# Gated cross-attention with a mixture of experts: V projection spread over the slots of a step, K halves in slots 0 and 1

## The diff under test

The K halves' slots go from (0, 3) to (0, 1), the residue `kr` on VectorE from slot 7 to slot 4. The three tiles of the V projection go from the end of the step into slots 10, 12 and 14 on PE, each behind the slot's scores and row score, and so do ScalarE's three copies of them, each behind the slot's exponential (slot 14: behind the context split).

```diff
-K_AT, X_AT, Q_AT, SUM_AT, DIV_AT, ATT_AT, OUT_AT, KR_AT = (0, 3), 5, 7, 2, 3, 6, 8, 7
+K_AT, X_AT, Q_AT, SUM_AT, DIV_AT, ATT_AT, OUT_AT, KR_AT = (0, 1), 5, 7, 2, 3, 6, 8, 4
+V_AT = (10, 12, 14)
...
+            def evict_v(b, t):
+                act.wait_ge(v_mm, NT * b.n + t + 1)
+                wait(act, pv_mm, UNITS * (b.n - 2))
+                nc.scalar.activation(vs[0:keys(t), b.buf, t, :, 0:D],
+                                     psum[0:keys(t), (D2, D1, D2)[t], 0:E].rearrange("p (h d) -> p h d", h=H),
+                                     ACT.Copy).then_inc(v_ready, 1)
...
                     if bl is not None and i == (K_AT[1] + 1 if at_start(bl) else SPLIT_AT) and not at_end(bl):
                         context_hi(bl + 1)
+                    if bv is not None and i in V_AT:
+                        evict_v(bv, V_AT.index(i))
...
-                if bv is not None:
-                    for t in range(NT):
-                        act.wait_ge(v_mm, NT * bv.n + t + 1)
-                        wait(act, pv_mm, UNITS * (bv.n - 2))
-                        nc.scalar.activation(vs[0:keys(t), bv.buf, t, :, 0:D],
-                                             psum[0:keys(t), (D2, D1, D2)[t], 0:E].rearrange("p (h d) -> p h d", h=H),
-                                             ACT.Copy).then_inc(v_ready, 1)
...
                             times_v(be, u)
+                    if bv is not None and i in V_AT:
+                        v_proj(bv, V_AT.index(i))
...
                 if bm is not None:
                     max_transpose(bm)
-                if bv is not None:
-                    for t in range(NT):
-                        v_proj(bv, t)
```

## The program it belongs to

```python
Q = (layernorm(x) @ Wq + bq); K = (ctx @ Wk + bk); V = (ctx @ Wv + bv)      # split in 16 heads
attn = softmax(einsum('bhqd,bhkd->bhqk', Q, K) / sqrt(16))
x = x + tanh(g_xattn) * ((attn @ V) @ Wo + bo)
h = layernorm(x)
topk_idx, topk_w = _route(h)          # 2 of 8 experts, sigmoid, grouped
routed = einsum('tei,ehi,te->th', relu(h @ up)**2, down, cw)
shared = relu(h @ shared_up.T)**2 @ shared_down.T
x = x + tanh(g_ffn) * (routed + shared)
```

## Baseline

| what | before |
|---|---|
| time, median of 3 (lowest to highest) | 809.51 us (808.37 to 813.83) |
| the profiled execution: time, span | 812.14 us, 810.3 us |
| busy share PE / DVE / ACT / POOL | 91% / 68% / 63% / 49% |
| busy of 15.0 us at 300 to 315 us: PE / DVE / ACT / POOL | 14.30 / 10.60 / 10.50 / 8.30 us |
| granted TensorE clock there | 1.00 |
| busy share of the DMA engines there | 0.83 |
| `vs` copy of ScalarE (L616), 96 times | 385 ns each |
| `qs<-mrow` transfer, issue to landing, min/median/max | 1.6/2.2/5.3 us |

### One profiled run, no edit

How to read it: one execution, slowest core, us unless ns; L and a number is a source line. 1 busy time by engine, 2 the same in 40 slices (tenths; PEclk the granted TensorE clock), 3 DMA queues, 4 the chain that set the end, 5 groups by cost and what they waited for, 6 DMA issues and landing times.

```text
span 810.3 us, 24665 instructions
## 1 busy us (share of the span) xinstructions
PE 737.3 (91%) x8306; PEld 636.1 (78%) x8306; DVE 548.9 (68%) x1351; ACT 511.7 (63%) x1185; POOL 400.8 (49%) x451
## 2 busy tenths in 40 slices
PE   3689699999999999989999999978889999999997
PEld 3567588878878888877878787757788898989996
DVE  2466467766776776777677676665685958677675
ACT  3355567766776766667676766565565666575663
POOL 7454455554555555455555545212454546464543
PEclk8789899999999999999999999997999999999999
DMA  5999978887988888798788988600010110101000
GB/s 149 179 180 261 193 158 182 183 192 164 187 186 160 192 176 184 175 173 195 152 191 171 189 178 165 150 12 26 6 40 2 46 37 17 53 0 52 0 27 26
DMA packets 93617, 101.48 MB, mean 125 GB/s; under 512 B 35384, under 2 KB 86912, under 8 KB 90496
## 3 DMA queue, kind: packets, MB, share of 16 engines
q1 hardware_dynamic: 93572, 100.89, 57.0%
HBM read 71.39 MB, written 29.21 MB: 124 GB/s over the span
## 4 chain that ended last, share of the span: by engine, by line
PE 63%; DVE 17%; issue 6%; DMA 5%; ACT 4%; SPq 3%; POOL 2%; ACTq 0%; DVEq 0%; POOLq 0%
PE psum L987 9%; PE psum L1101 8%; PE psum L924 7%; PE psum L1087 7%; PE psum L907 7%; PE psum L974 7%; PE psum L963 7%; DVE negmax L710 5%; DMA qs<-mrow 4%; PE psum L1015 3%; PE psum L945 3%; ACT probs L557 3%; DVE probs L866 2%; PE psum L1074 1%; PE psum L997 1%
## 5 line engine op out<-in xcount | busy, mean ns | idle before, releaser
L710 DVE TENSOR_REDUCE negmax<-psum 100x1 f32<-100x361 f32 x512 | 257.3, 528 | 115.0 <-PE psum L907 112.7
L557 ACT ACTIVATE probs<-psum 128x400 f32<-128x400 f32 x384 | 180.4, 510 | 50.6 <-PE psum L974 48.1
L907 PE MATMUL psum<-ks,qs 96*100 96x361 bf16 x512 | 164.2, 332 | 17.8 <-DVE negmax L710 11.1
L512 POOL TENSOR_TENSOR sq_lo<-sq,sq_hi 128x512 fp32r<-128x512 f32 (+2 forms) x84 | 99.0, 1180 | 110.4 <-ACT sq_hi L659 110.4
L974 PE MATMUL psum<-qs,ks 98*128 98x100 bf16 x1536 | 133.9, 209 | 16.6 <-ACT probs L557 7.7
L974 PEld LDWEIGHTS psum<-qs,ks 98*128 98x128 bf16 x1536 | 99.6, 99 | 55.7 <-ACT probs L557 25.5
L866 DVE SCALAR_TENSOR_TENSOR probs<-psum,cw,probs 128x256 f32<-128x256 f32 x200 | 83.4, 476 | 55.9 <-PE psum L1101 55.4
L654 ACT ACTIVATE probs<-psum 128x512 f32<-128x512 f32 (+2 forms) x84 | 46.4, 553 | 73.5 <-PE psum L1087 73.2
L907 PEld LDWEIGHTS psum<-ks,qs 96*100 96x100 bf16 x512 | 63.8, 125 | 35.8 <-DVE negmax L710 29.2
L1101 PE MATMUL psum<-down_hi,sq_hi 128*128 128x256 f32 x300 | 85.9, 286 | 6.3 <-DVE probs L866 2.5
L464 POOL TENSOR_TENSOR ctx_lo<-ctx_raw,ctx_hi 128x722 fp32r<-128x722 f32 x31 | 49.5, 1596 | 72.5 <-ACT ctx_hi L539 72.5
(11 more groups left out here) (129 smaller groups left out, 1732.5 us busy)
## 6 DMA issues: line engine op xcount, KB each, us to landing
kscr<-kp SPq DMA_DIRECT2D x32, 541.5 KB, 6.6
ks<-kscr SPq DMA_DIRECT2D x32, 541.5 KB, 6.8
ctx_raw<-in_ctx_t SPq DMA_DIRECT2D x32, 361.0 KB, 3.4
ks<-kscr SPq DMA_DIRECT2D x32, 361.0 KB, 7.8
qs<-qscr SPq DMA_DIRECT2D x192, 50.0 KB, 7.1
ks<-kscr SPq DMA_DIRECT2D x32, 180.5 KB, 8.8
qscr<-qp SPq DMA_DIRECT2D x32, 150.0 KB, 5.6
xl<-in_x SPq DMA_DIRECT2D x32, 100.0 KB
```

Source lines behind the costliest of these rows:

```text
L512: nc.gpsimd.tensor_tensor(sq_lo[:, j % 3, 0:n], sq[:, j % 2, 0:n], sq_hi[:, j % 3, 0:n], ALU.subtract).then_inc(lo_ready, 1)
L557: nc.scalar.activation(probs[0:KT, i], psum[0:KT, SCORE_BANK[i % 2], 0:HPU * SQ], ACT.Exp, scale=SCALE).then_inc(exp_ready, 1)
L710: nc.vector.tensor_reduce(negmax[:, h:h + 1], psum[0:SQ, ROW_BANK[h % 2], 0:SK], axis=AX_X, op=ALU.max, negate=True).then_inc(max_ready, 1)
L907: mm(psum[0:SQ, ROW_BANK[h % 2], 0:SK], qs[0:ROWS, b.buf, h], ks[b.buf][0:ROWS, h * SK:(h + 1) * SK], start=True, stop=True).then_inc(row_ ...
```

## Timing with the edit

Run time went up by 5.7%.

The changed kernel takes 857.19 us (854.03 to 860.56) against 810.94 us of the kernel before, measured beside it. The ratio is 1.057, with a 95% interval of 1.0512 to 1.0627. That is 46 us slower; 7 us faster was forecast.

A forecast was written before the change was run, and what follows sets the result against it. The prediction took TensorE to drive most of the 15.59 us step. V in the holes (0.1 to 0.2 us) and earlier K copies (0.1) sum to about 0.2 us a step, 7 us over 32 steps: 803 us, range 788 to 817.

The forecast's parts named there:

- V in the holes: Slots 10 to 15: three 0.73 us V pieces fill PE's idle 1.3 us a step; only 0.1 to 0.2 us is left.
- K's start: At the K projection: PE arrives about 308.1, waits for GpSimd's low part until 308.9; before, K began at 309.04.
- Both K halves early: Slots 0 and 1: first scores about 1 us later, covering the mrow transfer; ScalarE's K copies before the exponentials gain 0.1 us.
- The rival of 822 us: First scores wait for uncovered mrow transfer and K's copies, 0.5 us more a step: 822 us; slower by over 1%: 0.20.

## Review

### Why the forecast of 803 us was wrong

**The main cause was not in the sum: kr on VectorE in slot 4.** The forecast has no term for VectorE's residue kr, though the diff moves it from slot 7 to slot 4: it put that move at nothing. It is the cause of most of the loss. With kr alone put back to slot 7 the changed kernel took 826.17 us instead of 857.19, which is 31.0 of the 46 us. With V left at the end, kr's move from slot 7 to slot 4 took the kernel from 817.35 to 853.31 us, 36.0 us. The mechanism is VectorE's order of work. PE may run only two row scores ahead of VectorE's negmax. In slots 5 and 6 PE has but 0.35 us of scores and row scores and a small transpose each to do, so VectorE's time is the step's time there. PE waits 0.38 us for negmax in slot 5 with kr in slot 4 and with kr in slot 7 alike. A kr of 0.90 us put in front of the next negmax made PE wait another 0.55 us in slot 6: that row score came 1.27 us after the one before it instead of 0.55, and the Q projection 0.89 us later in the step (medians). The shortest steady step went from 15.80 to 16.65 us. In slot 7 kr is longer, 1.24 us, and is hidden behind the Q and output projections. With kr in slot 5, where it grew to 2.2 us, the kernel took 920.02 us and PE waited up to 2.0 us at once. GpSimd's bias add was held up by kr in slot 4 (1758 ns instead of 725), but of the loss this is only about 0.06 us a step: the transposes that read its result came 0.21 instead of 0.16 us after the row score ahead of them.

**The price in the clock was not in the sum.** Behind those waits the granted clock fell to 0.50 for some microseconds in seven steps, while the other steps with nearly the same waits kept full clock. Six of them lasted about 1.55 us more than their neighbours and one 3.1 us, together 12 us. The rest, 0.85 us in each of 28 steps, is 24 us. The two make 36 us, where the two pairs of runs measured 31.0 and 36.0 us. Every kernel with kr in slot 7 had full clock throughout from 180 to 500 us, and both with kr in slot 4 had falls, so these 12 us are kr's as well.

**V in the holes: the gain came, and K's wait took all of it.** The forecast argued that V's three pieces fill PE's idle time in slots 10 to 15, and that ScalarE's copies and the context's low part then hold K back. Two stretches of a step (us, medians of the steps from 180 to 500 us):

| stretch | before | K halves alone | V and K halves, kr in slot 7 | changed |
|---|---|---|---|---|
| first row score to the first times-V burst | 8.58 | 8.81 | 9.62 | 10.51 |
| that burst to the next step's first row score | 7.02 | 7.02 | 6.21 | 6.21 |

The second line shows the holes being used: 0.81 us come back (7.02 to 6.21). The forecast gave back nearly all of its gain to ScalarE and the context's low part and left 0.1 to 0.2 us. The first line shows where the gain went: 0.81 us between the second and the third column. All of it is K's start. With V at the end the first K half starts 0.03 us after the first row score, with V in the slots 0.88 us after it; the second row score comes 0.80 us later, and so does everything behind it up to the burst.

The forecast let K start 0.1 to 0.2 us earlier, 5.6 us after the exponential of unit 8 (the first of the last four) instead of 5.75. It started 5.52 us after it, but the 5.75 was read from the chain of waits, where K counts only from the end of the row score that it overlaps. In the timeline of the kernel before K's first matmul starts 5.48 us after that exponential. So K did not start earlier at all, and this term, 0.1 to 0.2 us a step, was nothing.

Moving V from the end to the slots, with K in slots 0 and 1 and kr in slot 7, left the median step nearly as it was (15.84 and 15.92 us) and took the whole from 817.35 to 826.17. Of these 9 us, 3.6 us lie in the last two steps of the phase, which have no V: at the step's end its absence shortened them (13.88 and 14.12 us), in the holes it gave nothing back (15.98 and 15.66 us). In the profiled execution another 4.3 us lie in four steps of 16.40 to 17.89 us, and in each of these the first scores wait 0.3 to 0.9 us for the mrow transfer, which from 100 to 500 us they never did with V at the end and the same K halves.

**K's start: a second wait was missed.** The forecast let PE reach K at 308.1 (4.8 us after that exponential), right behind the transpose of the maxima, and wait only for the context's low part. The first K half is written to the bank that this transpose is in, so it also waits for VectorE to read it, up to 0.7 us. V at the end had covered this as well. With the context split three slots earlier the low part was done 4.01 us after the exponential of unit 8 instead of 5.41, and yet K started at the same 5.52 us: the wait for the low part was gone, this one took its place, and the step stayed at 15.89 us.

**Both K halves early: a gain of 0.1 us a step was forecast, it was a loss.** With this alone the kernel took 817.35 us, 1.0061 of the kernel before (1.0012 to 1.011), and the step grew from 15.62 to 15.84 us. ScalarE's copies did leave the exponentials. But the K half in slot 3 had been PE work behind which VectorE caught up with its normalisation, reciprocal and division (0.41, 0.25 and 0.42 us) in slots 2 to 3. Without it PE waits 0.47 us for negmax in slot 5.

**The rival of 822 us** (first scores wait for the mrow transfer) named the right chain for V alone: with V moved and K and kr as before, PE waited 10.9 us for that transfer from 100 to 500 us, and the kernel took 832.98 us. With both K halves ahead of the first scores and kr in slot 7, 2.4 us of that wait were left, and in the changed kernel none. It was not what made the changed kernel slow.

### What to carry to other kernels

When an operation moves within a shared schedule, ask for each engine what the others do in the new slot: 0.9 us on VectorE is free beside a 2 us projection and costs nearly its full length beside 0.35 us of scores. Cost every constant that a diff touches, also the one that looks like a mere consequence. Before work that covers the end of a step is moved away, list all waits it covers (here the context's low part, the bank of the maxima and the mrow transfer), as taking one away only shows the next.

### What the runs showed of the hardware

Two-input operations of VectorE and GpSimd on SBUF tensors did not run side by side. kr (VectorE) beside the bias add (GpSimd): the add 1758 ns instead of 725, kr 0.90 us, and the add ended 0.58 us after kr every time. kr beside GpSimd's 1.47 us subtraction: kr 2.20 us instead of 0.90, and kr ended 0.77 us after the subtraction every time, in slot 5 and, with both K halves early, in slot 7 as well. In the first case the record of GpSimd's add starts 0.19 to 0.28 us before kr's, and yet it is the add that was held up, so the recorded starts alone did not tell which of the two would wait. The Trainium skill, page "SBUF — State Buffer", section "Who interferes with whom", states that a VectorE instruction with two SBUF inputs contends with a GpSimd instruction that reads SBUF, and that the ports they share are an exclusive lock. The added times here agree with it (1.03 us for a kr of 0.90, 1.30 us for a subtraction of 1.47).

TensorE's granted clock fell to 0.50 in the middle of a loop in which PE was busy 90% of the time (288 of 320 us), after two microseconds in which PE was busy 0.53 and 0.45 us, and stayed there for over three microseconds although PE was then busy throughout. In the step before, PE was busy 0.62 and 0.45 us of the same two microseconds, and the clock stayed full. The fall cost about 1.55 us in each step it struck, more than the wait of 0.55 us that kr had put ahead of it.
